# Keys in three tiles of 128 rows, zero-padded, in place of three tiles of 125: a two-layer cross-attention kernel

## The diff under test

The keys are three tiles of 128 columns or rows; the last has 119 keys and 9 of zeros. The context comes to the chip padded to 384 keys and, for the row tiles, in an order that makes each partition's three rows one piece. The value products have a stationary operand of 128 columns, the transposes of the probabilities (L1160 and L1778) 128 columns, and the products over keys run over 128 partitions. Scores, softmax and key products keep their 375 or 376 columns. The chunks of context that ACT and POOL split grow from 752 to 768 columns. Two memsets write the pads of the softmax buffers once; PE waits for each once.

```diff
-KEY_TILES, KEY_TILE = 3, 125
+KEY_TILES = 3
+KEYS_PAD = KEY_TILES * P
...
-    v_dram = nc.dram_tensor("v_rows", (BATCH, KEY_TILES, KEY_TILE, DIM), F32, kind="Internal").ap()
+    v_dram = nc.dram_tensor("v_rows", (KEY_TILES, BATCH, P, DIM), F32, kind="Internal").ap()
...
-    slot, half = CH * KEYS_EVEN, CH * HALF
+    slot, half = CH * KEYS_PAD, CH * HALF
...
-    k.c_raw = sb("ctx_raw", [P, 2, 2, KEYS_EVEN])
+    k.c_raw = sb("ctx_raw", [P, 2, 2, KEYS_PAD])
...
-            sp.dma_start(cn[0:KEY_TILE, :, :],
-                         k.ctx_nat[b].rearrange("(t p) d -> p t d", p=KEY_TILE)).then_inc(cn_in, 16)
+            sp.dma_start(cn[:, :, :], k.ctx_nat[:, b]).then_inc(cn_in, 16)
...
-            for rows in (slice(0, SEQ), slice(SEQ, KEY_TILE)):
-                sp.dma_start(cn[rows, kt, :], k.ctx_nat[0, kt * KEY_TILE + rows.start:
-                                                        kt * KEY_TILE + rows.stop]).then_inc(cn_in, 16)
+            sp.dma_start(cn[:, kt, :], k.ctx_nat[:, 0, kt]).then_inc(cn_in, 16)
...
+        dve.memset(e[:, KEYS:KEYS_PAD], 0.0).then_inc(ones_set, 1)
...
-                    mm = split_product(pe, v_bank[p % 2][0:KEY_TILE, :],
-                                       [q[t][:, c, kt * KEY_TILE:(kt + 1) * KEY_TILE] for q in ct],
+                    mm = split_product(pe, v_bank[p % 2][:, :],
+                                       [q[t][:, c, kt * P:(kt + 1) * P] for q in ct],
...
-                mm = pe.transpose(turn_bank[0:KEY_TILE, kt * SEQ:(kt + 1) * SEQ],
-                                  e[:, kt * KEY_TILE:(kt + 1) * KEY_TILE], k.ident[0:SEQ, 0:SEQ])
+                mm = pe.transpose(turn_bank[:, kt * SEQ:(kt + 1) * SEQ],
+                                  e[:, kt * P:(kt + 1) * P], k.ident[0:SEQ, 0:SEQ])
...
-                                   cn[0:KEY_TILE, kt, h * 512:(h + 1) * 512],
+                                   cn[:, kt, h * 512:(h + 1) * 512],
...
-        self.v = pair("e_v", [KEY_TILE, 2, KEY_TILES, P])
+        self.v = pair("e_v", [P, 2, KEY_TILES, P])
...
-        self.s_buf = sb("e_scores", [SEQ, 2, H, KEYS])
+        self.s_buf = sb("e_scores", [SEQ, 2, H, KEYS_PAD])
...
+        dve.memset(self.s_buf[:, :, :, KEYS:KEYS_PAD], 0.0).then_inc(self.padded, 1)
...
-    pt = pair("e_p_t", [KEY_TILE, KEY_TILES, HALF])
+    pt = pair("e_p_t", [P, KEY_TILES, HALF])
...
+            if s == 0:
+                pe.wait_ge(first.padded, 1)
...
-                    mm = pe.transpose(p_bank[c][0:KEY_TILE, h * SEQ:(h + 1) * SEQ],
-                                      s_buf[:, t, h, c * KEY_TILE:(c + 1) * KEY_TILE],
+                    mm = pe.transpose(p_bank[c][:, h * SEQ:(h + 1) * SEQ],
+                                      s_buf[:, t, h, c * P:(c + 1) * P],
```

More of the change, by code:

```diff
@@ L802, in batch @@
                                            [p[:, c * P:(c + 1) * P] for p in weight_tile(k, g)],
-                                           [p[t][:, c, :] for p in k.ctx_ring], c == 0, c == CH - 1)
+                                           [p[t][:, c, 0:KEYS_EVEN] for p in k.ctx_ring], c == 0, c == CH - 1)
                     mm.then_inc(acc, 1)
@@ L838, in layer0_phase @@
     nmax, total, inv = sb("c_nmax", [SEQ, 1]), sb("c_total", [SEQ, 1]), sb("c_inv", [SEQ, 1])
-    e = sb("c_exp", [SEQ, KEYS_EVEN])
-    et = sb("c_exp_t", [KEY_TILE, KEY_TILES, SEQ])
-    v_out = sb("v_out", [KEY_TILE, 2, 512])
+    e = sb("c_exp", [SEQ, KEYS_PAD])
+    et = sb("c_exp_t", [P, KEY_TILES, SEQ])
+    v_out = sb("v_out", [P, 2, 512])
     ln = NormBuffers(sb, "ln23", 1)
@@ L905, in store_v @@
                 kt, h = divmod(p, 2)
-                sp.dma_start(k.v_dram[b, kt, :, h * 512:(h + 1) * 512],
+                sp.dma_start(k.v_dram[kt, b, :, h * 512:(h + 1) * 512],
                              v_out[:, p % 2]).then_inc(v_stored[p % 2], 16)
@@ L961, in read_v @@
                 act.wait_ge(v_stored[p % 2], 16 * (3 * b + p // 2) + 16)
-                act.activation(v_out[:, p % 2], v_bank[p % 2][0:KEY_TILE, :], ACT.Copy).then_inc(v_read, 1)
+                act.activation(v_out[:, p % 2], v_bank[p % 2][:, :], ACT.Copy).then_inc(v_read, 1)
             act.wait_ge(maxed, b + 1)
@@ L974, in batch @@
             act.wait_ge(e_turned, b + 1)
-            act.activation(et[:, :, :], turn_bank[0:KEY_TILE, 0:KEY_TILES * SEQ].rearrange(
+            act.activation(et[:, :, :], turn_bank[:, 0:KEY_TILES * SEQ].rearrange(
                 "p (c t) -> p c t", c=KEY_TILES), ACT.Copy).then_inc(e_staged, 1)
@@ L1148, in batch @@
                 split_product(pe, score_bank[0:SEQ, 0:KEYS_EVEN], [q[:, c, :] for q in qp],
-                              [q[t][:, c, :] for q in ct], c == 0, False)
-            pe.wait_ge(ones_set, 1)
+                              [q[t][:, c, 0:KEYS_EVEN] for q in ct], c == 0, False)
+            pe.wait_ge(ones_set, 2)
             pe.wait_ge(q_low, 2 * b + 2)
@@ L1164, in batch @@
             pe.wait_ge(e_staged, b + 1)
-            pe.wait_ge(cn_in, 16 * b + 96)
+            pe.wait_ge(cn_in, 16 * b + 48)
             for h in range(2):
@@ L1432, in __init__ @@
         self.raw_q, self.raw_k = sb("e_raw_q", [P, 2, H, SEQ]), sb("e_raw_k", [P, 2, KEYS_EVEN])
-        self.raw_v = sb("e_raw_v", [KEY_TILE, 2, KEY_TILES, P])
+        self.raw_v = sb("e_raw_v", [P, 2, KEY_TILES, P])
         self.q, self.kt = pair("e_q", [P, 2, H, SEQ]), pair("e_k", [P, 2, KEYS_EVEN])
-        self.v = pair("e_v", [KEY_TILE, 2, KEY_TILES, P])
+        self.v = pair("e_v", [P, 2, KEY_TILES, P])
         self.mask_region = sb("e_mask_then_layer1_ffn", [P, BATCH * KEYS])
         self.mask = self.mask_region[0:SEQ, :].rearrange("q (b s) -> q b s", b=BATCH)
-        self.s_buf = sb("e_scores", [SEQ, 2, H, KEYS])
+        self.s_buf = sb("e_scores", [SEQ, 2, H, KEYS_PAD])
         self.mx, self.nm = sb("e_max", [SEQ, 2, H]), sb("e_nmax", [SEQ, 2, H])
@@ L1446, in __init__ @@
         self.q_stored = [sem(f"e_q_stored{i}") for i in range(4)]
-        self.mask_in = sem("e_mask_in")
+        self.mask_in, self.padded = sem("e_mask_in"), sem("e_padded")
         self.q_in, self.k_in, self.v_in = ([sem(f"e_{n}_in{i}") for i in range(2)] for n in ("q", "k", "v"))
@@ L1468, in load_v @@
             sp.wait_ge(self.v_low, s - 1)
-        sp.dma_start(self.raw_v[:, b % 2], self.k.v_dram[b, :, :, bass.ds(P * g, P)].rearrange(
+        sp.dma_start(self.raw_v[:, b % 2], self.k.v_dram[:, b, :, bass.ds(P * g, P)].rearrange(
             "c p d -> p c d")).then_inc(self.v_in[b % 2], 16)
@@ L1515, in mask_scores @@
             take_waits(dve, self.k.passed)
-            dve.tensor_tensor_reduce(self.s_buf[:, t, h, :], self.s_bank[h % 2][0:SEQ, 0:KEYS], self.mask[:, u, :],
+            dve.tensor_tensor_reduce(self.s_buf[:, t, h, 0:KEYS], self.s_bank[h % 2][0:SEQ, 0:KEYS], self.mask[:, u, :],
                                      1.0, LOWEST, ALU.add, ALU.max,
@@ L1526, in exps @@
             act.wait_ge(self.negated, 4 * s + h + 1)
-            act.activation(self.s_buf[:, t, h, :], self.s_buf[:, t, h, :], ACT.Exp, bias=self.nm[:, t, h:h + 1],
+            act.activation(self.s_buf[:, t, h, 0:KEYS], self.s_buf[:, t, h, 0:KEYS], ACT.Exp, bias=self.nm[:, t, h:h + 1],
                            accum_out=self.total[:, t, h:h + 1]).then_inc(self.exped, 1)
@@ L1535, in normalise @@
         for h in range(PER_GROUP):
-            dve.tensor_scalar(self.s_buf[:, t, h, :], self.s_buf[:, t, h, :], self.inv[:, t, h:h + 1], None,
+            dve.tensor_scalar(self.s_buf[:, t, h, 0:KEYS], self.s_buf[:, t, h, 0:KEYS], self.inv[:, t, h:h + 1], None,
                               ALU.mult).then_inc(self.normed, 1)
@@ L1584, in attention_phase @@
     k.a1_sb = sb("a1_sb", [P, CH, L1_EXPERTS * RANK + L1_EXPERTS])
-    sb("rotation_of_queries", [P, 416 + 4 * HALF + 2 * SEQ])
+    sb("rotation_of_queries", [P, 448 + 4 * HALF + 2 * SEQ])
     wo_first_low = sb("e_wo_first_low", [P, H, 256], F32R)
@@ L1658, in step @@
                     act.wait_ge(o_acc, s)
-                act.activation(pt[0][:, c, :], p_bank[c][0:KEY_TILE, 0:HALF], ACT.Copy).then_inc(pt_high, 1)
+                act.activation(pt[0][:, c, :], p_bank[c][:, 0:HALF], ACT.Copy).then_inc(pt_high, 1)
             if g == 0 and wo_tile(u, g) is not None:
@@ L1721, in step @@
                 dve.wait_ge(pt_high, 3 * s + c + 1)
-                dve.tensor_tensor(pt[1][:, c, :], p_bank[c][0:KEY_TILE, 0:HALF], f32(pt[0][:, c, :]),
+                dve.tensor_tensor(pt[1][:, c, :], p_bank[c][:, 0:HALF], f32(pt[0][:, c, :]),
                                   ALU.subtract).then_inc(pt_low, 1)
@@ L1999 @@
     ctx = np.asarray(ctx_4096)
-    ctx_t = np.zeros((BATCH, P, CH, KEYS_EVEN), ctx.dtype)
+    ctx_nat = np.zeros((BATCH, KEYS_PAD, DIM), ctx.dtype)
+    ctx_nat[:, :KEYS] = ctx
+    ctx_t = np.zeros((BATCH, P, CH, KEYS_PAD), ctx.dtype)
     ctx_t[..., :KEYS] = ctx.transpose(0, 2, 1).reshape(BATCH, CH, P, KEYS).transpose(0, 2, 1, 3)
@@ L2024 @@
     arrays = dict(
```

(2 more changed lines are left out.)

## What the kernel has to compute

```python
x = x + L0_xattn(layernorm(x), ctx)            # scores (112 x 375), softmax, attn @ ctx
x = x + L0_ffn(layernorm(x))                   # 4 low-rank experts, top 2
x = x + L1_xattn(layernorm(x), ctx, ctx, mask) # 32 query heads, 8 key/value heads of 128, rotation
x = x + L1_ffn(layernorm(x))                   # 8 low-rank experts, top 1

# inside L1_xattn
q = rope(query @ wq); k = rope(key @ wk); v = value @ wv
scores = einsum('bhqd,bhkd->bhqk', q, k) / sqrt(128)
attn = softmax(scores + m)
out = einsum('bhqk,bhkd->bhqd', attn, v) @ wo
```

## Where the time went without the edit

| what | value |
| --- | --- |
| median of 3 runs | 1881.44 us (1878.54 to 1882.74) |
| profiled execution | 1885.3 us, span 1883.3 us, granted clock 0.994 |
| PE / PEld busy | 1840.7 us (98%) / 1656.2 us (88%) |
| DVE / ACT / POOL busy | 1085.4 / 635.6 / 607.8 us |
| DMA, queue q1 | 187.80 MB, 31.6% of 16 engines' span |
| 1200 to 1600 us: PE, PEld, DVE, ACT busy | 398.59, 377.27, 308.78, 248.39 us |
| PE's waits for DVE at L1778 (`e_scores`) | 3.1 us in all, 6 times |
| PE's wait for the context rows at L1168 | 1.5 us, once |
| PE, value products (L203, 128*125, 128x512), 288 of one form | 114.2 us, mean 397 ns |
| PEld of those, mean / of 128x128 fp32r loads, mean | 185 ns / 188 ns |

### Its profile

How to read it: one execution, slowest core, us unless ns; L and a number is a source line. 1 busy time by engine, 2 the same in 40 slices (tenths; PEclk the granted TensorE clock), 3 DMA queues, 4 the chain that set the end, 5 groups by cost and what they waited for, 6 DMA issues and landing times.

```text
span 1883.3 us, 27818 instructions
## 1 busy us (share of the span) xinstructions
PE 1840.7 (98%) x9628; PEld 1656.2 (88%) x9628; DVE 1085.4 (58%) x2479; ACT 635.6 (34%) x1345; POOL 607.8 (32%) x427
## 2 busy tenths in 40 slices
PE   6999999999999999999999999999999999999996
PEld 5999999999777777779999999899999999999984
DVE  5631365656222222226666668877777777777765
ACT  4211210103122222221111114665656666566512
POOL 2323531317112222203222232543534345354313
PEclk9999999999999999999999999999999999999998
DMA  4112332345433333323222234332322323233222
GB/s 125 56 56 77 135 123 84 109 132 168 130 118 117 115 112 112 103 66 122 104 104 100 102 118 136 89 107 74 95 85 85 99 70 102 82 91 91 68 67 88
DMA packets 138047, 188.98 MB, mean 100 GB/s; under 512 B 41402, under 2 KB 107514, under 8 KB 137954
## 3 DMA queue, kind: packets, MB, share of 16 engines
q1 hardware_dynamic: 137954, 187.80, 31.6%
HBM read 141.14 MB, written 46.63 MB: 100 GB/s over the span
## 4 chain that ended last, share of the span: by engine, by line
PE 83%; DVE 4%; DMA 1%; issue 1%; POOL 1%; SPq 0%; ACT 0%; DVEq 0%; POOLq 0%; ACTq 0%
PE bank L203 73%; PE bank L1778 4%; PE bank L1168 2%; PE bank L183 1%; PE bank L196 1%; PE bank L100 1%; DVE e_scores L1536 1%; DMA aw_weights_then_ctx_rows<-in_ctx_nat 1%; DMA aw_weights_then_ctx_rows<-in_wk 0%; DVE e_scores L1516 0%; POOL w_rest_low L755 0%; DVE e_p_t_low L1722 0%; DVE k_rotated_sb L786 0%; DVE e_mask_then_layer_ffn L91 0%; PE bank L1153 0%
## 5 line engine op out<-in xcount | busy, mean ns | idle before, releaser
L203 PE MATMUL bank<-shared_operand_high,w_first_high 128*128 128x448 f32 (+1 forms) x768 | 278.7, 363 | 6.2 <-POOL w_first_low L490 2.7
L203 PE MATMUL bank<-shared_operand_high,w_first_low 128*128 128x448 f32 (+1 forms) x768 | 277.9, 362 | 0.0
L203 PE MATMUL bank<-shared_operand_low,w_first_high 128*128 128x448 f32 (+1 forms) x768 | 277.8, 362 | 0.0
L1527 ACT ACTIVATE e_scores<-e_scores,e_nmax 112x375 f32<-112x375 f32 x256 | 155.1, 610 | 128.2 <-DVE e_nmax L1520 122.7
L316 POOL TENSOR_TENSOR shared_operand_low<-ctx_raw,shared_operand_high 128x752 fp32r<-128x752 f32 x64 | 116.4, 1831 | 199.2 <-ACT shared_operand_high L312 199.1
L203 PEld LDWEIGHTS bank<-shared_operand_high,w_first_high 128*128 128x128 f32 x768 | 145.2, 189 | 16.9 <-POOL w_first_low L490 3.0
L203 PEld LDWEIGHTS bank<-shared_operand_high,w_first_low 128*128 128x128 f32 x768 | 145.1, 189 | 9.8
L203 PEld LDWEIGHTS bank<-shared_operand_low,w_first_high 128*128 128x128 f32 x768 | 145.3, 189 | 9.5
L1516 DVE CUSTOM_DVE_ANT_0 e_scores<-bank,e_mask_then_layer_ffn 112x375 f32<-112x375 f32 x256 | 139.9, 546 | 9.4 <-PE bank L203 0.4
L1317 POOL TENSOR_TENSOR w_first_low<-aw_weights_then_ctx_rows,w_first_high 128x1024 fp32r<-128x1024 f32 x30 | 72.1, 2404 | 218.8 <-ACT w_first_high L1299 218.8
L1497 POOL TENSOR_TENSOR e_v_low<-e_raw_v,e_v_high 125x384 fp32r<-125x384 f32 x64 | 65.0, 1016 | 235.8 <-ACT e_v_high L1486 235.8
(11 more groups left out here) (241 smaller groups left out, 4497.5 us busy)
## 6 DMA issues: line engine op xcount, KB each, us to landing
ctx_raw<-in_ctx_t SPq DMA_DIRECT2D x64, 376.0 KB, 3.7
e_raw_wo<-in_wo SPq DMA_DIRECT2D x32, 512.0 KB, 5.2
aw_weights_then_ctx_rows<-in_wq SPq DMA_DIRECT2D x30, 512.0 KB, 3.3
q_rotated<-q_rotated_then_x_rows SPq DMA_DIRECT2D x64, 224.0 KB, 1.9
e_raw_q<-q_rotated SPq DMA_DIRECT2D x64, 224.0 KB, 2.7
k_rotated<-k_rotated_sb SPq DMA_DIRECT2D x64, 188.0 KB, 1.9
e_raw_k<-k_rotated SPq DMA_DIRECT2D x64, 188.0 KB, 2.8
v_rows<-v_out SPq DMA_DIRECT2D x48, 250.0 KB
```

What stands on the lines that cost most here:

```text
L203: mm = pe.matmul(out, stationary[a], moving[b], start=(first and i == 0), stop=(last and i == 2))
L1527: act.activation(self.s_buf[:, t, h, :], self.s_buf[:, t, h, :], ACT.Exp, bias=self.nm[:, t, h:h + 1], accum_out=self.total[:, t, h:h + 1] ...
```

## Expected

The prediction took TensorE to bound the kernel wherever the change acts. From 1881.4 us it took 10.5 for transposes and 0.5 for the context load, and added 1.5 for value products and DVE waits: 1872 us, range 1866 to 1881.

## Measured

New time over old: 0.9964, so close to no change.

| | before | after |
| --- | --- | --- |
| median of 14 runs each | 1882.01 us (1877.15 to 1886.99) | 1875.29 us (1871.76 to 1878.48) |
| profiled execution / its span | 1885.3 / 1883.3 us | 1872.77 / 1870.7 us |
| PE busy / PEld busy | 1840.7 / 1656.2 us | 1829.2 / 1643.6 us |
| PE's waits for the softmax rows | 3.1 us, 6 times | 3.3 us, 6 times |
| PE's wait for the context rows | 1.5 us | none |

The ratio is 0.9964, 95% interval 0.9952 to 0.9975: 6.7 us faster by the medians.

The account below looks back on a forecast made before the run.

Parts of the forecast that it names:

- The main cause: Attention's 768 float32 transposes: 128 stationary columns instead of 125 save 13 to 15 ns each, 10.0 to 11.5 us in all.
- a saving on PE (TensorE's products) reaches the end: In attention, TensorE is busy 398.6 of 400 us, so almost all of a saving in its own stream reaches the end.
- new waits on DVE: At attention's transposes, DVE, 77% busy in attention, may give back 1 or 2 us.
- all other products cost the same: Products over 128 instead of 125 partitions cost the same; PE's instruction count and moving columns stay the same.
- loss for the value products: The 1152 value products: loads grow from about 185 to 188 ns, costing 0 to 1 ns each, at most 1.2 us.
- the 1.5 us wait for the first context rows: PE's wait for the first context load: it may land earlier, saving perhaps 0.5 us.
- the 24 transposes in layer 0: Layer 0's transposes: the wider stationary operand adds 0.3 us of saving.
- The other side: Layer norm's fast load not from 128 columns; 1920 value products and transposes lose 3 ns each, 5.8 us, 1887 us; slower 0.07.

## Review

### Why the prediction came out as it did

**The main cause was named, and it is shown.** The change makes the kernel faster because TensorE turns the softmax rows 9.7 us faster. The prediction was 1872 us, range 1866 to 1881; measured were 1875.29 us against 1882.01, and the interval of the ratio, 0.9952 to 0.9975, lies wholly below 1. The prediction said that the 768 float32 transposes of the softmax rows would get cheaper because their stationary operand grows from 125 to 128 columns, by 13 to 15 ns each, 10.0 to 11.5 us in all. The load's record fell from 189 to 140 ns and the 12 transposes of a step from 1.23 to 1.09 us; all 64 steps together give 9.7 us, about 12.6 ns for each transpose, so this term was put a little high. With these transposes alone widened, and everything else as before, the kernel took 1872.86 us beside 1881.33 (ratio 0.9947, interval 0.9930 to 0.9965), and attention was 10.6 us shorter, 9.7 of them in the transposes. By the medians that single edit gives more (8.5 us) than the whole change (6.7 us, ratio 0.9964). In one kernel with 128, 127 and 125 columns side by side the loads took 140, 190 and 189 ns, so the full 128 is what counts. In the kernel with the transposes alone widened, tiles began at keys 0, 125 and 250 and all 768 loads took 137 to 145 ns, so no aligned start is needed.

The Trainium skill, "TensorE: Matmul & The Clock Gate", section "Weight-path perf modes — Fast Weight Load (FWL) and DoubleRow", says that a faster weight load is on when the number of weights is 128 and the input type is not FP32. The step between 127 columns (190 ns) and 128 (140 ns) agrees with the first half, though no run here shows that this mode is what makes the load faster. The second half is not what these traces show: the loads that got faster are float32 (transposes), while the fp32r loads of the value products took 188 ns at 128 columns and 186 at 125. The measurement decides.

**That a saving on PE (TensorE's products) reaches the end: right.** PE waited 3.1 us for the softmax rows before and 3.3 us after. The 1 to 2 us set aside for new waits on DVE (the vector engine) did not come. The sum had taken 1.5 us for these waits and the value products together, where its own terms gave 1.0 to 3.2.

**The step that failed: that all other products cost the same.** The sum held 0 to 1.2 us of loss for the value products and nothing for the keys and queries. Measured:

- The 1152 value products, which build the value rows of layer 1 while layer 0 runs, came 4.0 ns closer together (236.0 to 232.0), about 4.5 us gained where up to 1.2 us was to be lost. With the 1.5 us wait for the first context rows gone, which had been put at 0.5 us, and about 0.3 us from the 24 transposes in layer 0, that is the 6.4 us of layer 0 (396.7 to 390.3). Neither 128 columns in two of the three tiles at the old places (235.1 ns in these tiles, 235.2 in the same tiles before) nor the padded context rows with the old tiles (236.3 ns) brought it alone. The wait is not the change's alone: in five other kernels that load the context rows as before it was 0.3 to 1.2 us.
- The 1404 query products in the stage of the layer 1 queries, whose code and operands the change does not touch and whose buffers are allocated ahead of the first resized one, went from 202.7 to 206.7 ns: 5.3 us lost. With nothing but the buffers' sizes changed the kernel lost the same 5.3 us in this stage and took 1886.98 us beside 1881.62. Padding the context rows, which moves the buffers behind the context staging by 128 bytes, left the queries at 202.7 ns, and so did widening layer 1's softmax rows by 3 words instead of 9. So the cause is with the widened softmax buffers of the two layers and the buffers that these move, alone or together with the 128 bytes.
- The key products went from 172.2 to 173.3 ns, about 1.7 us over 1536 of them. The padded rows of the context alone did that. The rest of the keys' loss is mostly one wait for POOL (the GpSimd engine), which splits the weights: 1.5 us in all before, 2.7 and 1.7 us in the two traces of after.

Together: 9.1 us gained in attention and 6.4 in layer 0, 5.3 lost in the queries and 1.9 to 3.5 in the keys, leaves 6.7 to 8.3 us, against 6.7 measured by the medians. The prediction was 3.3 us too low: 0.6 us because the kernel before measured 1882.01 us and not 1881.4, and 2.8 us because a gain of 9.5 us was forecast and 6.7 us came. It had no term for the 7.2 to 8.8 us lost in stages that the change only moves in memory or pads. That it came so close is partly luck, since the 4.5 us of the value products, which it did not foresee either, made up for more than half of that loss.

**The other side did not happen.** The rival was that the layer norm's transposes were fast for another reason than their width, and each load would cost 3 ns more, 1887 us. The 3 ns are real for fp32r loads (185 to 188 ns), but with two tiles of value products widened layer 0 took 396.3 us against 396.7, so they cost nothing that shows.

**What stays open.** The traces do not say why a product of the same shape and operands runs at 202.7 ns in one build and 206.7 in another, nor which of the moved buffers matters. Nor is it known what the value products need to run at 232.0 ns: widening all three tiles, padded rows and aligned tile starts were never tried together without the rest of the change. Nor is it known why the output-projection products of attention took 2.2 us less in the kernel with the transposes alone widened.

### What to carry to other kernels

Before costing a change of tile width, look in the trace for the same kind of instruction at the new width: here the layer norm's transposes showed in two rows what the main term would be. For short float32 transposes on a saturated TensorE, load all 128 columns, even if the extra columns are thrown away; overlapping tiles give that with 3 spare words in each softmax row and none of the re-layout, and that kernel took 1872.86 us. And when a re-layout gains less than its main term, compare instruction counts in equal windows of the stages that it should not touch. When tiles of one kernel are compared side by side, compare the same tiles in the kernel before too: the third tile of the value products was 2.6 ns slower than the others already there.

### What the runs showed of the hardware that was not expected

- A float32 stationary load of 128 columns took 140 ns and of 127 columns 190 ns in the same trace; each transpose of 112 columns then begins about 12 ns sooner (1.09 us against 1.23 for 12).
- Back-to-back fp32r products of 448 columns ran at one of two mean spacings, 202.7 or 206.7 ns at a granted clock of 1.00, for a whole stage of 288.5 or 293.8 us. In the faster builds most single gaps were 199 to 203 ns (1101 of 1401), in the slower ones nearly all were 206 ns or more (1360 of 1401). Two traces of the changed program gave the same spacing, and resizing buffers that the products do not read switched it.
- The 376-column key products ran 172.2 ns apart with rows of their moving operand 376 words apart, and 173.3 with rows 384 apart; with the buffers resized but the rows left at 376 words they stayed at 172.2.
